# Dummy matmuls moved and one inverse square root taken a step earlier in an xLSTM-attention and MoE kernel

### What does this kernel compute?

```python
# layer 1: mLSTM cell, 8 heads of 32; q = layernorm(x), k = v = context
C = qk * exp(log_D - max_log_D)                     # causal, per head
h = (C / (normalizer + EPS)) @ v                    # then a layer norm of h over D, times ln_scale
x = x + layernorm(h) * ln_scale
# layer 2: mixture of experts on layernorm(x): 8 experts, top 2, 512 slots for each expert
rank = cumsum(sel, axis=0) - sel                    # place of a token in its expert's list
xg = xpad[buf]                                      # tokens gathered by expert
out = gelu(xg @ W1 + b1) @ W2 + b2                  # 256 -> 1024 -> 256
x = x + scatter_add(out * gate)
```

### Which lines change?

A batch numbered `NBATCH - 2` is batch 6. Its inverse root on ScalarE moves from lag 4 (step 16, behind `pair_exp(5)`) to lag 3 (step 15), with a wait for `row_ready` of the batch before it. On TensorE, the five dummy matmuls between `log_decay(0)` and step 0 go, and five are added after `ranks(b)` in the steps 16 to 19 that have such a batch: steps 16 (batch 5) and 18 (batch 6).

```diff
--- before.py
+++ after.py
@@ -577,8 +577,9 @@
                     nc.scalar.activation(oT_sb[:, :], ps_o[:, :], ACT.Copy).then_inc(oT_copied, 1)
                 if (b := batch_at(step, 6)) is not None and b <= 5:
                     pair_exp(b)
-                if (b := batch_at(step, 4)) == NBATCH - 2:
+                if (b := batch_at(step, 3)) == NBATCH - 2:
                     act.wait_ge(x1_stats, b + 1)
+                    act.wait_ge(row_ready, b)
                     inverse_root(rs_1, mv_1).then_inc(rs_1_ready, 1)
                 if (b := batch_at(step, 4)) is not None and b < NBATCH - 1:
                     act.wait_ge(x1_rstd, b + 1)
@@ -1102,7 +1103,6 @@
                 last.then_inc(o_done, 1)
 
             log_decay(0)
-            keep_clock(5, ps_o[:, :])
             for step in range(STEPS):
                 if 0 <= step - 1 < UNITS:
                     attend(step - 1)
@@ -1128,6 +1128,8 @@
                         keep_clock(13 if b == NBATCH - 2 else 4, ps_s[:, 0:512])
                 if (b := batch_at(step, 6)) is not None:
                     ranks(b)
+                    if UNITS <= step < UNITS + 4:
+                        keep_clock(5, ps_s[:, 0:512])
                 if (b := batch_at(step, 6)) is not None and b + 1 < NBATCH:
                     pe.wait_ge(f_taken, min(b + 3, NBATCH))
                     counts(b)
```

### Where does the old version spend its time?

How to read it: one execution, slowest core, us unless ns; L and a number is a source line. 1 busy time by engine, 2 the same in 40 slices (tenths; PEclk the granted TensorE clock), 3 DMA queues, 4 the chain that set the end, 5 groups by cost and what they waited for, 6 DMA issues and landing times.

```text
span 355.7 us, 6786 instructions
## 1 busy us (share of the span) xinstructions
PE 328.1 (92%) x2378; PEld 265.4 (75%) x2397; DVE 226.0 (64%) x540; ACT 197.7 (56%) x391; POOL 202.2 (57%) x273
## 2 busy tenths in 40 slices
PE   8798798999999988999999999999999999999960
PEld 3555476777777754468999999999999999998960
DVE  6852859989898892036764766656757666595320
ACT  1356575775768543036756657566666666666400
POOL 3380812347687563617725965748659556684660
PEclk9989999999999976799999999999999999999995
DMA  6960392012222028185354444544546442000110
GB/s 187 315 236 0 106 337 62 31 57 80 76 92 89 30 92 267 47 269 173 108 166 151 144 153 135 164 151 125 167 128 189 146 116 60 29 17 21 51 68 1
DMA packets 34377, 43.03 MB, mean 121 GB/s; under 512 B 4482, under 2 KB 27728, under 8 KB 34216
## 3 DMA queue, kind: packets, MB, share of 16 engines
q1 hardware_dynamic: 28648, 32.84, 30.0%
q0 software_dynamic: 4608, 9.53, 7.8%
q10 hardware_dynamic: 1088, 0.24, 0.3%
HBM read 30.71 MB, written 14.81 MB: 128 GB/s over the span
## 4 chain that ended last, share of the span: by engine, by line
PE 74%; DVE 9%; issue 5%; POOL 5%; ACT 3%; POOLq 0%; DVEq 0%; ACTq 0%
PE ps_s L1194 25%; PE ps_a L1211 11%; PE ps_f L1211 6%; PE ps_o L1211 6%; PE ps_s L939 5%; PE ps_s L988 2%; PE ps_o L1066 2%; POOL slots L420 2%; PE ps_x L1173 2%; PE ps_a L1225 2%; PE ps_x L1124 1%; PE ps_a L1052 1%; PE ps_f L976 1%; PE ps_x L1101 1%; PE ps_x L1150 1%
## 5 line engine op out<-in xcount | busy, mean ns | idle before, releaser
L643 ACT ACTIVATE g_f<-ps_s,b_cols 128x512 f32<-128x512 f32 x64 | 44.0, 688 | 61.9 <-PE ps_s L1194 61.7
L911 DVE TENSOR_TENSOR w_lo<-w_raw,w_hi 128x512 fp32r<-128x512 f32 x56 | 43.4, 775 | 55.1 <-ACT w_hi L649 54.9
L474 POOL DMA_INDIRECT acc<-out_dram,token x32 | 35.8, 1119 | 28.4 <-DMA out_dram<-res,token 20.2
L918 DVE TENSOR_TENSOR g_lo<-g_f,g_hi 128x512 fp32r<-128x512 f32 x64 | 48.9, 764 | 4.8 <-ACT g_hi L653 4.8
L1194 PE MATMUL ps_s<-x_hi,w_hi 128*128 128x512 f32 x128 | 51.0, 399 | 0.3 <-DVE x_lo L875 0.3
L484 POOL DMA_INDIRECT out_dram<-res,token x32 | 33.7, 1053 | 29.7 <-DVE res L902 22.8
L1194 PE MATMUL ps_s<-x_lo,w_hi 128*128 128x512 f32 x128 | 50.4, 393 | 0.0
L1194 PE MATMUL ps_s<-x_hi,w_lo 128*128 128x512 f32 x128 | 50.3, 393 | 0.0
L420 POOL DMA_INDIRECT slots<-row,slot_i x32 | 32.8, 1024 | 24.3 <-DVE slot_i L783 14.1
L653 ACT ACTIVATE g_hi<-g_f 128x512 fp32r<-128x512 f32 x64 | 39.8, 622 | 0.3
L649 ACT ACTIVATE w_hi<-w_raw 128x512 fp32r<-128x512 f32 x56 | 34.8, 622 | 0.0
(11 more groups left out here) (232 smaller groups left out, 778.9 us busy)
## 6 DMA issues: line engine op xcount, KB each, us to landing
w_raw<-in_L_ffn_W_dram SPq DMA_DIRECT2D x64, 256.0 KB, 2.9
slots<-pad_row SPq DMA_DIRECT2D x1, 4160.0 KB, 16.4
xg<-slots SPq DMA_DIRECT2D x7, 520.0 KB, 4.7
x_all<-in_x_dram SPq DMA_DIRECT2D x4, 512.0 KB, 9.9
c_all<-in_ctx_dram SPq DMA_DIRECT2D x4, 512.0 KB, 10.1
out_dram<-x_all SPq DMA_DIRECT2D x8, 256.0 KB, 2.3
b_b<-in_L_ffn_b_dram SPq DMA_DIRECT2D x1, 1024.0 KB, 6.8
xg<-slots SPq DMA_DIRECT2D x4, 130.0 KB, 2.3
```

Of the source, the lines that this page charges most:

```text
L474: nc.gpsimd.indirect_dma_start(acc[:, t, :], None, out_rows, bass.IndirectOffsetOnAxis(ap=token[:, e % 3, t:t + 1], axis=0), bounds_check= ...
L643: nc.scalar.activation(g_f[:, g % 3, :], ps_s[:, (g % 2) * CAP:(g % 2 + 1) * CAP], ACT.Gelu, bias=b1_cols[:, g:g + 1]).then_inc(gelu_done, 1)
L911: nc.vector.tensor_tensor(w_lo[(e + 1) % 2][:, j, :], w_raw[:, j, :], w_hi[(e + 1) % 2][:, j, :].bitcast(F32), ALU.subtract).then_inc(w_lo ...
L918: nc.vector.tensor_tensor(g_lo[:, g % HJ, :], g_f[:, g % 3, :], g_hi[:, g % HJ, :].bitcast(F32), ALU.subtract).then_inc(g_lo_ready, 1)
```

### How fast was the old version?

| | before |
|---|---|
| median of 3 runs | 356.09 us |
| lowest, highest | 353.19, 357.4 us |
| the profiled execution: its time, its span | 357.4 us, 355.7 us |
| TensorE busy, share of the span | 328.1 us, 92% |
| mean granted TensorE clock | 0.965 |
| VectorE, ScalarE, GpSimd busy | 226.0, 197.7, 202.2 us |

### What was expected?

Only the end of attention was taken to move the end, through TensorE's half-clock dummies ahead of `turn_slots(0)`. About 2 us at most likely, less over the median, with the slip absorbed, summed to 1.5 us gained: 354.6 us, range 351.8 to 358.0.

### Did it help?

Run time went up by 0.67%.

| | before | changed |
|---|---|---|
| median of 19 runs | 355.41 us | 357.68 us |
| lowest, highest | 352.87, 359.86 us | 355.84, 358.46 us |
| ratio to before, 95% interval | | 1.0067 [1.0046, 1.0088] |
| the profiled execution: its time, its span | 357.4, 355.7 us | 357.51, 355.8 us |
| mean granted clock of the profiled execution | 0.965 | 0.979 |

The account below looks back on a forecast made before the run.

Parts of the forecast that it names:

- a held clock at the end of attention: TensorE from batch 6's row to the 44 dummies ahead of `turn_slots(0)`: no fall to 1.2 GHz, gaining about 2 us.
- Taking the five dummies out saves nothing and leaves TensorE idle for about a microsecond more: Before step 0: the next `log_decay`'s weight loads wait for ScalarE's `decay` anyway, 0.59 us after the last dummy load.
- The late dummies keep the clock up in the tail: Steps 16 and 18: added dummies fill TensorE's idle time and make both clock falls at the end of attention less likely.
- The ceiling of the gain: At `turn_slots(0)`: at most 154.2 - 151.4 = 2.8 us, more likely about 2, and less over the median.
- The slip of 1.6 us in the `oT_sb` copy: ScalarE, step 16: the copy waits for batch 6's statistics, about 1.6 us later; absorbed if the clock holds.
- The load of expert 0's rows had landed by about 151.4 us: Ahead of `turn_slots(0)`: the rows were there while the 44 dummies ran until 154.16 us, leaving at most 2.8 us to gain.
- The estimate for the 44 dummies at full clock, 9.4 us: Ahead of `turn_slots(0)`: at 11 instructions started in 2 us, the dummies end near 152 us, not 154.16.
- The worst case: End of attention: idle time moves ahead of `turn_back(15)`, clock falls, 1.6 us slip plus ten half-clock dummies; up to 359 us.

### Why was the prediction wrong?

The prediction was 354.6 us, a gain of about 1.5 us that rested on some 2 us from a held clock at the end of attention; measured was a loss of 0.67%, 357.68 us against 355.41 us, inside the range of 351.8 to 358.0 us but in the other direction. **The main cause is the removal of five dummy matmuls ahead of step 0.** Without them TensorE's granted clock falls to half speed from 44 to about 51 us, and the stretch from `log_decay(0)` to the statistics of batch 6 takes 84.7 us in place of 81.8 us. With that removal alone the kernel took 357.04 us, 0.74% [0.39, 1.09] above before. A second, smaller part is why nothing offset it: with the five back in their place, the moved root and the late dummies together gave a ratio of 1.0028 [0.9996, 1.0060], and with the five ahead of `log_decay(0)` 1.0032 [1.0004, 1.0060], no gain where one of 0.4% was forecast.

1. *Taking the five dummies out saves nothing and leaves TensorE idle for about a microsecond more.* Both halves were right: ScalarE's first `decay` began 1.25 us after `log_decay(0)` in either kernel, and TensorE idled 1.18 us. **The step that failed is the one left out behind it: the idle time was priced at zero.** The clock's reaction to idle time was counted only at the end of attention. The price, 2.8 to 2.9 us in the traces, is more than the whole forecast gain. TensorE is busy nearly all the time there (2.00 of every 2 us from 46 to 52 us in the changed kernel), so much of the half clock goes into the time: the 16 products of `attend(0)` took 1.98 us in place of 1.09 us.

2. *The late dummies keep the clock up in the tail.* In part. Over 128 to 140 us all five profiles with the late dummies have 1.00 and the three without show a fall (0.63 and 0.78 in the two stretches of 6 us before). Behind the last slots, at the wait for `placed`, they don't secure it: over 140 to 146 us three of the five have 1.00, but the late dummies alone had 0.72 and a second profile of the changed kernel 0.75, where before had 0.50. In the first profile of the changed kernel the clock was 1.00 over all of 128 to 152 us, and the stretch from the statistics of batch 6 to the first expert matmul fell from 31.40 to 29.56 us, 1.84 us. But the profiled execution of before was a bad sample of that stretch. A kernel with the same code there and only the first dummies out needed 29.00 us. The ceiling of the gain was read from one execution, the slowest of three, as the prediction itself said; it allowed for this by taking its gain down to 1.5 us, and not far enough.

3. *The slip of 1.6 us in the `oT_sb` copy is absorbed if the clock holds.* The slip was 1.40 us (in the kernel with the root alone). Against the profiled execution of before, whose last slots are placed 17.46 us after the statistics of batch 6, it is absorbed. Against a kernel whose clock holds too it isn't: with the late dummies this takes 16.41 us with the root moved and 15.01 us without. Late dummies alone gave a ratio of 0.9966 [0.9935, 0.9997], together with the root 1.0028. The 13 dummies ahead of the last ranks, which took over 5 us at half clock, no longer hide the slip once they take about 3 us at full clock.

4. *The load of expert 0's rows had landed by about 151.4 us, so up to 2.8 us can be gained.* Misread. The row of 1.76 us on SyncE's queue is the issuing of four transfers; each lands later, 2.3 us after its issue in the median of this stretch before and 2.4 us after. With the last one issued near 151.0 us, it lands near 153.3 us (an estimate from these), so less than 1 us of the 2.8 was there without a faster chain ahead of the load. In the changed kernel the 44 dummies ended at 153 us, and TensorE's last wait for that DMA ended at 154.6 us. The estimate for the 44 dummies at full clock, 9.4 us, was near the 9.67 us measured, though it doesn't follow from the row named for it: 11 instructions in 2 us would make 8.0 us. The Trainium skill, page "DMA: Bandwidth & Descriptors", section "Anatomy of one DMA — SWDGE (gpsimd) path", gives a DMA issued from GpSimd a fixed part of about 2.0 us. The trace agrees with it for GpSimd's scatters (2.4 us in the median in this stretch before), and the loads of 130 KB issued from SyncE took about as long, 2.3 us.

The worst case was forecast as slower through a late idle stretch and dummies at half clock, 359 us. The loss came the other way: the clock up to the last slots held, and that in the first steps fell.

How large the part of the five first dummies is within the changed kernel is known less well than that it is there. By medians it is 2.57 us (355.11 with the five back in place) and 2.50 us (355.26 with them ahead of the wait, same chip), by the differences of ratios 0.39% and 0.32%, which is 1.1 to 1.4 us, by the means of the two kernels on that chip 1.8 us, and by the traces 2.8 to 2.9 us. The executions of the changed kernel spread from 355.84 to 358.46 us; what parts the low ones from the high ones wasn't found.

### What carries over to other kernels?

Dummy matmuls that delay nothing aren't free to remove: look up the clock in the windows that follow them, and price a fall there by what the engine does while the clock is down (7 us at half clock here). When a kernel's own executions differ by 1 to 2%, a gain read from one profile is a gain against that execution; take the stretch from more than one before using it as a ceiling. An instruction that waits early in an in-order list holds up all that stands behind it (1.4 us here), and slack that exists only because another engine runs at half clock goes when that is mended.

### What did the runs show of the hardware?

The clock doesn't follow the last idle stretch. After 1.18 us idle behind `log_decay(0)` it fell to 0.50 when TensorE had been busy 1.08 us of the 2 us from 40 to 42 us and 1.15 us of the next 2, and stayed at 1.00 when these were 1.46 and 1.78 us, with the same 1.18 us idle and five dummies ahead of `log_decay(0)`. With five behind it, in an execution whose `log_decay(0)` started at the same time within 0.1 us, they were 1.08 and 1.68 us, and it stayed at 1.00 too. The Trainium skill, page "TensorE: Matmul & The Clock Gate", section "What's actually happening", says that a clock gate with the levels 1.2 and 2.4 GHz is set by how busy the engine has been recently, which is what these runs show.

Falls also move between executions of like code. One at 15 to 20 us (granted clock about 0.7 there) stands in the profiles of before, of the late dummies alone and of root and late dummies, and their `log_decay(0)` starts at 42.86 to 42.93 us. In the other kernels with the same code up to there it starts at 42.20 to 42.28 us, and their clock is 1.00 over 15 to 20 us; one of them, with the root alone, had its fall at 10 to 15 us (0.66) and starts at 42.27 us. The kernel with the five dummies ahead of `log_decay(0)` had no fall before 20 us and yet kept its clock at 44 us, so it isn't an early fall that keeps it there. So stretches were compared from `log_decay(0)` on, and not from the start of the span.
